# First block of a cross-attention kernel on one Trainium2 core: Wq loaded and split first, K and V products spread over slots 0 to 14

## The chip, the cores and the metric

The kernel runs on one core of one Trainium2 chip (trn2). Its time is the device time of one execution in microseconds (us), and a smaller time is better. The core has five engines, each with its own instruction queue that it works through in order: TensorE (PE in the rows, with its weight loads as PEld), VectorE (DVE), ScalarE (ACT), GpSimd (POOL) and SyncE (SP), which here only issues DMA transfers. They wait for each other on semaphores. Matrix products land in PSUM, eight banks of 128 x 512 fp32.

## What is computed

One transformer layer in fp32, two batches of 2048 tokens, width 512, with 16 heads of 32 over 128 context tokens per batch, and a feed-forward part of inner width 2048:

```python
x = x + xattn(layernorm(x), ctx, ctx, mask, Wq, bq, Wk, bk, Wv, bv, Wo, bo)
x = x + ffn(layernorm(x), W1, b1, W2, b2)      # relu

# xattn
qh, kh, vh = heads(q @ Wq.T + bq), heads(ctx @ Wk.T + bk), heads(ctx @ Wv.T + bv)
scores = where(mask == 0, -1e9, qh @ kh.T / sqrt(32))
out = (softmax(scores) @ vh) @ Wo.T + bo
```

## The kernel before

Attention comes first, the feed-forward part second; each takes roughly half of the time. In attention the 4096 tokens are eight blocks of 512 tokens (4 tiles of 128), alternating between the batches. The order of work on every engine is written out by hand: a block has 16 slots, slot u being one head (unit u), and the tables at the head of the program (`STEPS`, `X_SLOTS`, `PV_SLOTS`, `READS`, `STATS_SLOTS`) say what else TensorE and VectorE do in a slot. The first block (`blk.first`) has an extra load: the K and V projections of the context, which all later blocks use.

Matrix products with the weights Wq, Wo, W1 and W2 are made of three fp32r products each (`three`): each operand is split into a high part, rounded to fp32r, and a low part, the remainder; lo x hi, hi x lo and hi x hi are added up in PSUM. ScalarE makes the high part with a copy, VectorE or GpSimd the low part with a subtraction. K and V are made by plain fp32 products, which show as two MATMUL rows per instruction in the trace.

The beginning, in order. SP loads four tiles of x, the context, Wk, Wq, the first mask, Wv and the bias of V, then, as each tile of x is turned (`x_done`), the four tiles of the next block, Wo and the residual rows. VectorE makes layer-norm statistics (`count`, `mean`), GpSimd the reciprocal deviations (`rstds`), VectorE normalises (`normalise`). TensorE runs 52 warm-up transposes, then turns the four tiles (`x_turn`), makes three of the four K products (`k_product(0)` to `(2)`, one for each four heads), and then the first query projection, job "q0" of 12 fp32r matmuls in the order k by k, lo x hi, hi x lo, hi x hi. That job waits for all of Wq: three quarters are split by ScalarE (`wq_hi`) and VectorE (`wq_lo`), and the last quarter by GpSimd (`split`, semaphore `wq_split`). ScalarE copies the result out with its bias (`q_copy`), and `scores(blk, 0)` of block 0 begins.

Within a block: `scores(blk, c)` at slots 0, 4, 8 and 12 makes the scores of four heads, VectorE adds the mask and takes the maximum (`read_scores`), ScalarE does four exponentials per slot (`exps`), VectorE inverts the sums (`invert`), GpSimd scales (`scale`), TensorE turns the result three slots later (`turn`), ScalarE copies it out (`pT_out`), and TensorE multiplies by V (`p_v`) at slots 3, 7, 11 and 15. `projections` runs the steps of the query jobs "q" (heads groups 1 to 3) and "q0" (group 0 of the next block), and of the output jobs "o" of the block before, which block 0 has none of. Four tiles of the next block are turned at slots 2, 5, 9 and 10 (`x_turn`), and VectorE copies each out in two steps (`x_both`).

In block 0 of the kernel before, `KV_SLOTS` puts the last K product behind the projections of slot 0 and both V products, eight fp32 matmuls of 512 columns, into slot 1; VectorE takes them out (`k_out(3)`, `v_out(0)`, `v_out(1)`) in slots 1 and 2.

PSUM banks: 0 to 3 hold scores, 4 and 5 are a ring for turns, x and P V (`RING_BANK`), 6 and 7 hold the jobs (`JOB_BANK`).

## Time and profile before

| what | value |
|---|---|
| time, median of 3 runs (lowest, highest) | 1054.57 us (1051.95, 1056.94) |
| time of the profiled execution | 1051.59 us |
| its span, from the first to the last instruction | 1049.8 us |
| TensorE busy | 1022.5 us, 97% of the span |
| VectorE busy | 730.3 us, 70% |
| GpSimd busy | 655.7 us, 62% |
| ScalarE busy | 580.3 us, 55% |
| mean granted TensorE clock | 0.995 of full speed |

The time of the profiled execution is 1.8 us more than its span. The busy shares are averages over stages that differ: attention fills the first 0.4 of the span, and its first block starts with nothing loaded. Idle time counts only on the engine that the others wait for.

### The profile page before, as it was taken

To read this page: it belongs to the slowest core of one execution; us is meant where nothing else is said; L and a number is where in the kernel's file an instruction comes from. 1 tells how busy PE (TensorE), PEld (TensorE's weight loads), DVE (VectorE), ACT (ScalarE), POOL (GpSimd) and SP (SyncE) were. 2 spreads that over 40 slices of the span, in tenths; PEclk is the share of its full clock that TensorE was granted. 3 is DMA by queue.
4 is the path that set the end of the run, shared out by engine and by line. 5 is a ranking of instruction groups with operands and counts; after the bars stand their busy time and mean duration, and the time that the engine had idled before them with its cause. 6 is when DMAs were issued, how large, how long until landed. Compare 5 with 4: busy or idle time off the path is not lost.

```text
span 1049.8 us, 19005 instructions
## 1 busy us (share of the span) xinstructions
PE 1022.5 (97%) x5796; PEld 817.5 (78%) x5796; DVE 730.3 (70%) x2069; ACT 580.3 (55%) x1616; POOL 655.7 (62%) x586
## 2 busy tenths in 40 slices
PE   8889999999999889999999999999999999999998
PEld 7567777777777658888888888888888888888887
DVE  6678788788788777566696656777656769555554
ACT  2688888889898654344454343355344444434331
POOL 2475665666687577657497667566755658675630
PEclk9989999999999999999999999999999999999999
DMA  9112222222323333221145122117221115212102
GB/s 341 38 35 81 82 92 82 70 81 84 128 92 101 100 108 106 75 75 41 41 141 181 41 83 60 60 55 232 74 70 51 60 40 169 93 61 62 41 21 81
DMA packets 77961, 92.54 MB, mean 88 GB/s; under 512 B 5296, under 2 KB 42672, under 8 KB 77872
## 3 DMA queue, kind: packets, MB, share of 16 engines
q1 hardware_dynamic: 77440, 91.51, 27.3%
q8 instruction: 36, 0.59, 0.2%
q14 instruction: 53, 0.43, 0.1%
q10 hardware_dynamic: 432, 0.01, 0.0%
HBM read 74.72 MB, written 16.78 MB: 87 GB/s over the span
## 4 chain that ended last, share of the span: by engine, by line
PE 85%; DVE 7%; ACT 4%; issue 2%; POOL 1%; DMA 0%; SPq 0%; DVEq 0%; ACTq 0%; POOLq 0%
PE bank L589 25%; PE bank L591 25%; PE bank L590 24%; PE bank L647 3%; ACT sc L876 3%; PE bank L615 2%; PE bank L636 2%; PE bank L656 2%; DVE sc L1225 2%; DVE xT_lo L1119 1%; POOL x_raw L1480 1%; DVE oT_hi L1153 1%; DVE xn L1107 1%; PE bank L664 1%; ACT pT L869 1%
## 5 line engine op out<-in xcount | busy, mean ns | idle before, releaser
L1281 DVE TENSOR_TENSOR res<-bank,res 128x512 f32<-128x512 f32 x256 | 175.7, 689 | 159.6 <-PE bank L591 156.8
L1437 POOL TENSOR_TENSOR sc<-sc,row_inv 128x512 f32<-128x512 f32 x128 | 140.5, 1099 | 121.4 <-DVE row_inv L1214 121.0
L876 ACT ACTIVATE sc<-sc,neg_max 128x128 f32<-128x128 f32 x512 | 198.3, 394 | 6.3 <-DVE neg_max L1225 6.3
L961 ACT ACTIVATE part<-bank,b_col 128x512 f32<-128x512 f32 x128 | 88.1, 688 | 204.5 <-PE bank L591 204.3
L589 PE MATMUL bank<-w_hi,h_lo 128*128 128x512 f32 x512 | 199.6, 390 | 0.2
L591 PE MATMUL bank<-w_hi,h_hi 128*128 128x512 f32 x512 | 199.4, 389 | 0.0
L590 PE MATMUL bank<-w_lo,h_hi 128*128 128x512 f32 x512 | 199.2, 389 | 0.0
L589 PE MATMUL bank<-op_hi,a_lo 128*128 128x512 f32 x448 | 177.8, 397 | 2.6 <-DVE op_lo L1142 2.3
L591 PE MATMUL bank<-op_hi,a_hi 128*128 128x512 f32 x448 | 175.1, 391 | 0.0
L590 PE MATMUL bank<-op_lo,a_hi 128*128 128x512 f32 x448 | 175.0, 391 | 0.0
L1466 POOL TENSOR_TENSOR a_lo<-a_raw,a_hi 128x512 fp32r<-128x512 f32 x64 | 72.4, 1136 | 142.0 <-ACT a_hi L913 142.0
L975 ACT ACTIVATE h_hi<-part 128x512 fp32r<-128x512 f32 x128 | 81.0, 633 | 142.1 <-DVE part L1258 139.4
L1265 DVE SCALAR_TENSOR_TENSOR h_lo<-part,h_hi 128x512 fp32r<-128x512 f32 x128 | 113.1, 884 | 8.5 <-ACT h_hi L975 6.5
L1225 DVE CUSTOM_DVE_ANT_0 sc<-bank,mask_bias 128x128 f32<-128x128 f32 x512 | 114.7, 284 | 3.1 <-PE bank L636 2.7
L589 PEld LDWEIGHTS bank<-w_hi,h_lo 128*128 128x128 f32 x512 | 96.1, 188 | 21.2 <-issue 1.0
L591 PEld LDWEIGHTS bank<-w_hi,h_hi 128*128 128x128 f32 x512 | 96.1, 188 | 20.1
L590 PEld LDWEIGHTS bank<-w_lo,h_hi 128*128 128x128 f32 x512 | 96.1, 188 | 20.1
L1258 DVE TENSOR_TENSOR part<-bank,part 128x512 f32<-128x512 f32 x96 | 66.2, 689 | 57.1 <-ACT part L961 42.9
L869 ACT ACTIVATE pT<-bank 128x512 f32<-128x512 f32 x128 | 75.7, 592 | 51.5 <-PE bank L647 51.3
L589 PEld LDWEIGHTS bank<-op_hi,a_lo 128*128 128x128 f32 x448 | 84.4, 188 | 22.0 <-DVE op_lo L1142 4.4
L1472 POOL TENSOR_TENSOR w_lo<-w_raw,w_hi 128x512 fp32r<-128x512 f32 x64 | 93.3, 1459 | 11.2 <-ACT w_hi L987 11.2
L876 ACT ACTIVATION_READ_ACCUMULATOR sc<-sc,neg_max 128x1 f32 x512 | 99.0, 193 | 0.0
(80 smaller groups left out, 1861.1 us busy)
## 6 DMA issues: line engine op xcount, KB each, us to landing
a_raw<-in_w SPq DMA_DIRECT2D x64, 256.0 KB, 3.2
w_raw<-in_w SPq DMA_DIRECT2D x32, 512.0 KB, 3.5
xn<-in_x SPq DMA_DIRECT2D x32, 256.0 KB, 2.7
res<-in_x SPq DMA_DIRECT2D x32, 256.0 KB, 2.6
x_between<-res SPq DMA_DIRECT2D x32, 256.0 KB, 2.1
xn<-x_between SPq DMA_DIRECT2D x32, 256.0 KB, 3.5
res<-x_between SPq DMA_DIRECT2D x32, 256.0 KB, 4.1
out<-res SPq DMA_DIRECT2D x32, 256.0 KB, 2.5
```

The source lines that it names most:

```text
L589: pe.matmul(out_ap, a_lo, b_hi, start=start, stop=False, skip_group_check=goes_on)
L590: pe.matmul(out_ap, a_hi, b_lo, start=False, stop=False, skip_group_check=goes_on)
L591: return pe.matmul(out_ap, a_hi, b_hi, start=False, stop=stop, skip_group_check=goes_on)
L869: act.activation(pT[:, c % 2, j, :], RING_BANK[blk.ring("turn", slot - LAG) % 2][:, :], ACT.Copy).then_inc(pT_ready, 1)
L876: last = act.activation(sc[:, n, t, :], sc[:, n, t, :], ACT.Exp, bias=neg_max[:, n, t:t + 1], scale=-1.0, accum_out=row_sum[:, n, t:t + 1])
L961: act.activation(part[k][:], UP_BANK[X][:, :], ACT.Relu if k == 3 else ACT.Identity, bias=b1_col[:, m:m + 1]).then_inc(lifted, 1)
L975: act.activation(h_hi[p % 2][:, place, :], part[held][:], ACT.Copy if k == 2 else ACT.Relu).then_inc(h_hi_done, 1)
L1225: last = dve.tensor_tensor_reduce(sc[:, u % DEPTH, t, :], S_BANK[j][:, t * KEYS:(t + 1) * KEYS], mask_bias[:, blk.b, t, :], -1.0, 3.4e38, ...
L1265: dve.scalar_tensor_tensor(h_lo[p % 2][:, place, :], part[held][:], 0.0, h_hi[p % 2][:, place, :].bitcast(F32), ALU.max, ALU.subtract).the ...
L1281: dve.tensor_tensor(res_of(t), ACC_BANK[t % 4][:, :], res_of(t), ALU.add).then_inc(added, 1)
L1437: pool.tensor_tensor(sc[:, n], sc[:, n], row_inv[:, n, :].unsqueeze(2).to_broadcast([P, 4, KEYS]), ALU.mult).then_inc(scaled, 1)
L1472: pool.tensor_tensor(w2_lo[p % 2][:, m], w2_raw[:, m], w2_hi[p % 2][:, m].bitcast(F32), ALU.subtract).then_inc(w2_ready, 1)
```

## The change

The loads are put in another order. Wq comes right behind x, in four transfers of one quarter each with a semaphore of its own (`in_wq[k]`); then the context, then only the first 128 columns of Wk (head group 0), then the mask. The rest of Wk, Wv, and the bias of V move behind the next block's tiles of x. Wk gets another place in SBUF, next to Wq and Wo, since it now lives longer.

All four quarters of Wq are split by ScalarE and VectorE, and GpSimd's `split` goes. ScalarE makes `wq_hi` ahead of `x_hi`. VectorE makes the first two `wq_lo` ahead of `normalise`, the other two behind it. TensorE makes only K product 0 ahead of the first query job, and that job has its own order (`first_q`): for each k hi x hi and lo x hi, which need no low part of x, and at its end the four hi x lo.

The other products are put into block 0 by the table `KV_STEPS`: K 1 at slot 0, K 2 at 3, V 0 in two halves at 4 and 5, K 3 at 9, V 1 in two halves at 10 and 14. They use other banks, K 0 to 3 the banks 0, 4, 7, 6 and V both times bank 7, which is a job bank; hence new waits, `q_out` ahead of K 2, K 3 and V 1, `v_ready` ahead of query job 3 of block 0 and of job 1 of block 1, and `k_ready` ahead of the next "q0". VectorE takes each out in the slot behind it (`late`), and does two of the four statistics of the next block in slot 0.

```diff
-KV_SLOTS = {0: "k", 1: "v"}
+KV_STEPS = {0: ("k", 1, 0, 4), 3: ("k", 2, 0, 4), 4: ("v", 0, 0, 2), 5: ("v", 0, 2, 4), 9: ("k", 3, 0, 4),
+            10: ("v", 1, 0, 2), 14: ("v", 1, 2, 4)}
...
-        X_BANK, K_BANK, V_BANK = JOB_BANK + RING_BANK, bank[0:2] + RING_BANK, RING_BANK
+        X_BANK, K_BANK, V_BANK = RING_BANK + S_BANK[1:3], [bank[0], bank[4], bank[7], bank[6]], [bank[7], bank[7]]
...
+            for k in range(KC):
+                sp.dma_start(wq_raw[:, k, :], wqT[k * P:(k + 1) * P, :]).then_inc(in_wq[k], 16)
             sp.dma_start(ctx_raw[:], rows(ctxT)).then_inc(in_k, 16)
-            sp.dma_start(wk_raw[:], rows(wkT)).then_inc(in_k, 16)
-            sp.dma_start(wq_raw[:], rows(wqT)).then_inc(in_wq, 16)
+            sp.dma_start(wk_raw[:, :, :P], rows(wkT)[:, :, :P]).then_inc(in_k, 16)
             sp.dma_start(mask_sb[:, 0], mask_v[0, 0]).then_inc(in_mask[0], 16)
-            sp.dma_start(wv_raw[:], rows(wvT)).then_inc(in_v, 16)
-            sp.dma_start(bv_row[:], bv.to_broadcast([P, D])).then_inc(in_bv, 16)
...
+            sp.dma_start(wk_raw[:, :, P:], rows(wkT)[:, :, P:]).then_inc(in_wk, 16)
+            sp.dma_start(wv_raw[:], rows(wvT)).then_inc(in_v, 16)
+            sp.dma_start(bv_row[:], bv.to_broadcast([P, D])).then_inc(in_bv, 16)
...
+            def k_product(c):
+
+                pe.wait_ge(in_k if c == 0 else in_wk, 32 if c == 0 else 16)
+                if c == 2:
+                    pe.wait_ge(q_out, 2)
+                elif c == 3:
+                    pe.wait_ge(q_out, 3)
...
+            def v_steps(b, k0, k1):
+
+                if k0 == 0 and b == 0:
+                    pe.wait_ge(in_v, 16)
+                    pe.wait_ge(k_ready, 3)
+                elif k0 == 0:
+                    pe.wait_ge(q_out, 4)
...
+            def first_q(dst):
+
+                tok = slice(0, P)
+                pe.wait_ge(x_hi_done, TILES)
+                for k in range(KC):
+                    pe.wait_ge(wq_ready, k + 1)
+                    pe.matmul(dst[:, :], wq_hi[:, k, tok], xT_hi[0][:, k, :], start=(k == 0), stop=False)
+                    pe.matmul(dst[:, :], wq_lo[:, k, tok], xT_hi[0][:, k, :], start=False, stop=False)
+                pe.wait_ge(x_out, TILES)
+                for k in range(KC):
+                    last = pe.matmul(dst[:, :], wq_hi[:, k, tok], xT_lo[0][:, k, :], start=False, stop=(k == KC - 1))
+                last.then_inc(job_done, 1)
...
-            pe.wait_ge(in_k, 32)
             k_product(0)
-            k_product(1)
-            pe.wait_ge(x_out, TILES)
-            k_product(2)
-            pe.wait_ge(wq_ready, KC - 1)
-            pe.wait_ge(wq_split, 2)
-            job_steps(JOB_BANK[0], "q0", 0, 0, KC)
-            pe.wait_ge(k_ready, 2)
+            first_q(JOB_BANK[0])
+            pe.wait_ge(k_ready, 1)
...
+                    if blk.first and (kind, which, k0) == ("q", 3, 0):
+                        pe.wait_ge(v_ready, 1)
...
+            wq_lo_out(0)
+            wq_lo_out(1)
             for t in range(TILES):
                 normalise(t, 1)
+            wq_lo_out(2)
+            wq_lo_out(3)
...
-            pool.wait_ge(in_wq, 16)
-            split(wq_raw[:, KC - 1, :], wq_hi[:, KC - 1, :], wq_lo[:, KC - 1, :], wq_split, 0)
```

Three places in the order of instructions. First TensorE, from the end of the turned x to the first scores; in the kernel before (wk_raw is Wk, xT the turned x):

```order
L706 MATMUL bank<-ctx_raw,wk_raw 128x256 x12
L589 MATMUL bank<-xT_hi_65,wq_lo 128x512
L590 MATMUL bank<-xT_lo_66,wq_hi 128x512
L591 MATMUL bank<-xT_hi_65,wq_hi 128x512
...
L636 MATMUL bank<-kT,qT 128x128 [waits q_out,k_ready]
```

and in the changed kernel:

```order
L674 MATMUL bank<-ctx_raw,wk_raw 128x256 [waits in_k]
L674 MATMUL bank<-ctx_raw,wk_raw 128x256 x3
L725 MATMUL bank<-xT_hi_65,wq_hi 128x512 [waits wq_ready,x_hi_done]
L726 MATMUL bank<-xT_hi_65,wq_lo 128x512
...
L729 MATMUL bank<-xT_lo_66,wq_hi 128x512 [waits x_out]
L729 MATMUL bank<-xT_lo_66,wq_hi 128x512 x3
L638 MATMUL bank<-kT,qT 128x128 [waits q_out,k_ready]
```

Eight K matmuls have left this place, and the four matmuls with the low part of x stand last.

Second, VectorE between the layer-norm statistics and the first scores; before:

```order
L1107 TENSOR_SCALAR xn<-xn,mean_var,rstd 128x512 [waits rstd_ready,in_cols]
L1107 TENSOR_SCALAR xn<-xn,mean_var,rstd 128x512 [waits rstd_ready] x3
L1119 TENSOR_TENSOR xT_lo_66<-bank,xT_hi_65 128x4x128 [waits x_hi_done] x4
L1167 TENSOR_SCALAR kT<-bank,bk_col 128x256 [waits k_done]
L1177 TENSOR_TENSOR wq_lo<-wq_raw,wq_hi 128x512 [waits wq_hi_done] x3
L1167 TENSOR_SCALAR kT<-bank,bk_col 128x256 [waits k_done] x2
```

and in the changed kernel:

```order
L1198 TENSOR_TENSOR wq_lo<-wq_raw,wq_hi 128x512 [waits wq_hi_done,in_cols]
L1198 TENSOR_TENSOR wq_lo<-wq_raw,wq_hi 128x512 [waits wq_hi_done]
L1133 TENSOR_SCALAR xn<-xn,mean_var,rstd 128x512 [waits rstd_ready] x4
L1198 TENSOR_TENSOR wq_lo<-wq_raw,wq_hi 128x512 [waits wq_hi_done] x2
L1145 TENSOR_TENSOR xT_lo_66<-bank,xT_hi_65 128x4x128 [waits x_hi_done] x4
L1193 TENSOR_SCALAR kT<-bank,bk_col 128x256 [waits k_done]
```

The low parts of Wq went from behind the low part of x to in front of it, and are four instead of three.

Third, TensorE in slots 8 to 11 of block 0 of the changed kernel; of these rows the two with L674 and the two with L686 are new there, and the rest stands as before:

```order
L649 MATMUL bank<-ident,sc 128x128 [waits scaled,pT_ready]
L649 MATMUL bank<-ident,sc 128x128 x3
L674 MATMUL bank<-ctx_raw,wk_raw 128x256 [waits q_out,in_wk]
L674 MATMUL bank<-ctx_raw,wk_raw 128x256 x3
L649 MATMUL bank<-ident,sc 128x128 [waits scaled,oT_ready]
L649 MATMUL bank<-ident,sc 128x128 x3
L617 MATMUL bank<-ident,xn 128x128 [waits normed,pT_ready]
L617 MATMUL bank<-ident,xn 128x128 x3
L686 MATMUL bank<-wv_raw,ctx_raw 128x512 [waits q_out]
L686 MATMUL bank<-wv_raw,ctx_raw 128x512
```

Before, these slots held only scores, turns and one P V product; K 3 and the first half of V 1 are now between them.

## Rows read from the trace of the kernel before

**Rows 1.** Windows: length, busy PE PEld DVE ACT POOL, clock, DMA share, GB/s.

```profile
0.00:67.56 67.56, 57.49 (x396) 42.68 (x397) 46.39 (x201) 37.89 (x146) 30.98 (x37) 0.95 0.46 157
67.56:1049.80 982.24, 965.02 (x5400) 774.81 (x5400) 683.88 (x1869) 542.44 (x1471) 624.73 (x550) 1.00 0.26 83
...
21.68:37.98 16.30, 16.30 (x88) 10.86 (x88) 8.25 (x44) 5.42 (x25) 3.67 (x5) 1.00 0.39 134
37.98:46.56 8.58, 7.43 (x74) 5.46 (x73) 6.47 (x41) 8.47 (x36) 4.27 (x4) 1.00 0.14 48
46.56:58.38 11.82, 7.95 (x68) 4.72 (x64) 9.24 (x46) 11.18 (x48) 10.38 (x12) 0.71 0.16 46
58.38:67.56 9.18, 7.12 (x72) 5.00 (x69) 7.44 (x43) 7.12 (x29) 6.06 (x6) 1.00 0.10 29
```

**Rows 2.** Timeline of TensorE, first products and first scores: start, length, what.

```profile
10.03 2.03 PE L615 MATMUL bank<-ident,xn 128*128 128x128 f32 x16
11.89 5.35 PE L706 MATMUL bank<-ctx_raw,wk_raw 128*128 128x256 f32 x24
17.69 0.50 PE L589 MATMUL bank<-xT_hi,wq_lo 128*128 128x512 f32 x1 [0.46 <-DVE wq_lo L1177]
...
21.68 1.17 PE L636 MATMUL bank<-kT,qT 32*128 32x128 f32 x32 [0.94 <-ACT qT L884]
```

**Rows 3.** Timeline of VectorE ahead of the first scores.

```profile
7.74 0.18 DVE L1103 BATCH_NORM_AGGREGATE mean_var<-stats 128x2 f32<-128x6 f32 x1
9.42 1.92 DVE L1107 TENSOR_SCALAR xn<-xn,mean_var,rstd 128x512 f32<-128x512 f32 x4 [1.50 <-POOL rstd L1420]
11.35 2.48 DVE L1119 TENSOR_TENSOR xT_lo<-bank,xT_hi 128x512 fp32r<-128x512 f32 x4
14.25 0.69 DVE L1177 TENSOR_TENSOR wq_lo<-wq_raw,wq_hi 128x512 fp32r<-128x512 f32 x1
14.86 1.76 DVE L1177 TENSOR_TENSOR wq_lo<-wq_raw,wq_hi 128x512 fp32r<-128x512 f32 x1
16.55 1.09 DVE L1177 TENSOR_TENSOR wq_lo<-wq_raw,wq_hi 128x512 fp32r<-128x512 f32 x1
```

**Rows 4.** Timeline of GpSimd and ScalarE in the same stretch.

```profile
14.35 1.73 POOL L1413 TENSOR_TENSOR wq_lo<-wq_raw,wq_hi 128x512 fp32r<-128x512 f32 x1
16.16 2.26 POOL L1430 TENSOR_SCALAR mask_bias<-mask_sb 128x512 f32<-128x512 int32 x1
13.59 1.67 ACT L890 ACTIVATE wq_hi<-wq_raw 128x512 fp32r<-128x512 f32 x3 [0.80 <-DMA wq_raw<-in_wqT]
```

**Rows 5.** DMA issues of the first 80 us: size, microseconds from issue to landing.

```profile
wk_raw<-in_wkT SPq DMA_DIRECT2D x1, 1024.0 KB, 7.7
wq_raw<-in_wqT SPq DMA_DIRECT2D x1, 1024.0 KB, 9.9
```

**Rows 6.** Issue queue of SyncE: start and length of the issue.

```profile
3.08 0.51 SPq L446 DMA_DIRECT2D wk_raw<-in_wkT  x1
3.63 0.63 SPq L447 DMA_DIRECT2D wq_raw<-in_wqT  x1
```

**Rows 7.** Critical chain, its piece on the two V products: start, length.

```profile
27.54 6.87 PE bank L664 x16
```

**Rows 8.** Timeline of TensorE in block 0: three waits and two P V products.

```profile
41.33 0.66 PE L615 MATMUL bank<-ident,xn 128*128 128x128 f32 x4 [1.15 <-ACT pT L869]
45.56 1.07 PE L656 MATMUL bank<-pT,v_sb 128*32 128x512 f32 x8
53.96 1.12 PE L615 MATMUL bank<-ident,xn 128*128 128x128 f32 x4 [0.73 <-DVE xT_lo L1119]
56.58 1.87 PE L656 MATMUL bank<-pT,v_sb 128*32 128x512 f32 x8 [0.66 <-DVE xT_lo L1119]
64.78 0.63 PE L647 MATMUL bank<-ident,sc 128*128 128x128 f32 x4 [0.96 <-POOL sc L1437]
```

**Rows 9.** Window of TensorE alone: length, busy, granted clock, DMA share, GB/s.

```profile
52.00:58.00 6.00, 4.50 (x20) 0.50 0.28 83
```

## What the changed kernel will do, and why

> **What bounds the kernel now.** I read the windows first. TensorE is busy for 965.0 of the 982.2 us behind 67.56 us, so from there on its own work sets the end; in the first 67.56 us it is busy for only 57.5, and its clock averages 0.95 [rows 1]. The change touches no instruction behind the first block except one wait. So I treat the 982.2 us as fixed and ask one question: when do the first scores of block 1 start, which is at 67.56 us now? The time of the profiled execution is 1.8 us more than its span, and I keep that too.
>
> Next I read the timeline of TensorE. The beginning runs until the first scores at 21.68 us: x is turned from 10.03 on, three K products take 5.35 us, then there is a wait of 0.46 us for the low part of Wq, and the first query job starts at 17.69 [rows 2]. From the job's start to the first scores it is 3.99 us (12 matmuls, ScalarE's copy and two hand-overs). Block 0 then takes 45.88 us, in four stretches of four slots: 16.30, 8.58, 11.82 and 9.18 [rows 1]. In the first TensorE never stops; in the other three it is busy for 7.43, 7.95 and 7.12 us. So the block has all its extra work in its first stretch, and idle time in the other three, where ScalarE and VectorE set the pace.
>
> **The change, part A: the start of the first scores.** In the old order VectorE makes the three low parts of Wq only behind the low part of x, from 14.25 us on, and the second of them takes 1.76 us and the third 1.09 where the first takes 0.69 [rows 3]. GpSimd was subtracting its own quarter of Wq from 14.35 to 16.08 and making the mask from 16.16 on [rows 4], so I take 0.69 as the price of one alone, with 0.62 from start to start (the first started at 14.25, the second at 14.86).
>
> When Wq lands: Wk, 1 MB, lands at 3.08 + 7.7 = 10.8 us, and Wq, the next MB, at 3.63 + 9.9 = 13.5 [rows 5, 6], thus 2.7 us per MB. In front of Wk's end lie 2.5 MB, and so x (1 MB) ends near 10.8 - 1.5 x 2.7 = 6.75. In the new order the quarters of Wq follow: about 7.4, 8.1, 8.8 and 9.5 us, the context at 10.8, the first 128 columns of Wk at 11.5 to 12 (0.25 MB in shorter pieces). ScalarE's high part takes 0.56 each (1.67 for three [rows 4]), so they are there at 8.0, 8.7, 9.4 and 10.1.
>
> VectorE is done with the statistics at 7.92, and its normalising waits until 9.42 for the reciprocals [rows 3]. The two low parts fit into that wait: 8.1 to 8.7 and 8.8 to 9.45. Their cover is 1.50 us of idle VectorE; if a quarter lands a microsecond late the cover is gone and x is turned that much later. Normalising then runs from 9.45 to 11.4, the other two low parts to 12.6, the low part of x (2.48 us) to 15.1.
>
> TensorE: x turned at 12.0, as now (11.89 is the next start). K product 0 is 8 of the 24 rows, 1.78 us, to 13.8. The first eight matmuls of the job need only Wq and the high part of x, which are there; they are two thirds of a job of about 3 us (what 3.99 leaves without ScalarE's copy and the hand-overs), and end at 15.8, behind the low part of x at 15.1. So nothing waits, and the first scores start at 13.8 + 3.99 = 17.8 us: **3.9 us earlier**. GpSimd's mask (now last ready at 16.16 + 2.26 = 18.4) starts when the mask lands, 12.5, and is ready at 14.8, before the first scores end at 18.9. The loads that SP now issues behind the next block's x (rest of Wk, Wv) add 1 + 0.75 + 1 MB behind about 13 us: by 2.7 us per MB the rest of Wk lands near 17.5 to 18 and is wanted at about 19.7, Wv near 20.5 and is wanted at about 30.
>
> At this place the Trainium skill would argue against four transfers for Wq. Its page "DMA: Bandwidth & Descriptors", section "Bandwidth", says to batch transfers to 1 MiB or more, since smaller ones stay below the peak. Taken as a slowdown of the four quarters it is the second rival below. The trace has 2.7 us per MB only for 1 MB pieces in the rows I use.
>
> **Part B: block 0.** Eight K rows more must go into it (K 1 and K 2 instead of none; K 3 stays in the block): 2 x 1.78 = 3.56 us. The V work is the same, 6.87 us for 16 rows [rows 7], but it leaves the stretch where TensorE never stops.
> - Stretch 1: 16.30 - 6.87 + 1.78 = 11.2 us (K 1 and K 2 instead of K 3).
> - Stretch 2: V 0 comes in, 3.44, the wait of 1.15 us for ScalarE goes [rows 8], since V 0 stands in front of it: 8.58 + 3.44 - 1.15 = 10.9. A new wait: query job 3 uses bank 7, and so waits until VectorE has taken V 0 out, one turn of x behind the last V matmul. The nearest row is a 128x512 pass of VectorE, 0.69, with hand-overs: 0.9, bounds 0 and 1.5. I take 11.7.
> - Stretch 3: this one has slack, and half its loss is the clock. From 52 to 58 us the granted clock is 0.50, that is 1.2 GHz instead of 2.4 [rows 9], after a stretch in which TensorE was mostly waiting; the P V product takes 1.87 us there against 1.07 [rows 8], and one turn of x 1.12 against 0.66. K 3 (1.78) and half of V 1 (1.72) come in. At full clock its own work is scores 1.1, four turns and two turns of x at 0.45, P V 1.0: 4.8, and 8.3 with the new. Lower bound 9.7, VectorE's busy 9.24 plus one K copy of 0.48; upper bound 11.82 + 3.5 = 15.3, if nothing overlaps. The waits that I expect to stay are the two on the low part of x [rows 8], since the second of two turns of x is still one slot behind the first. At half clock they read 0.73 and 0.66; at full clock the VectorE work behind them is unchanged, and they grow to about 1.4 each: 8.3 + 2.8 = 11.1. If the clock falls again, 11.8. I take 11.2.
> - Stretch 4: half of V 1 comes in just in front of the turn that now waits 0.96 us for GpSimd [rows 8]: 9.18 + 1.72 - 0.96 = 9.9.
>
> Sum: 11.2 + 11.7 + 11.2 + 9.9 = 44.0 us against 45.88, **1.9 us less** though 3.56 us of work came in. Block 1 starts at 17.8 + 44.0 = 61.8 us instead of 67.56: 5.8 us. Everything else on the list is hidden: GpSimd's `split` (1.73 us of it the subtraction [rows 4]) stood on no path but that of VectorE's slower neighbours; the two statistics moved to slot 0 take VectorE about 2 x (0.69 + 0.18) us (a pass of 512 columns and an aggregate [rows 3]) in a stretch where it is busy for 8.25 of 16.30 [rows 1]; without that cover they would cost their 1.7 us. The waits in later blocks (`v_ready`, `k_ready`) are met 10 us ahead.
>
> In the profiled execution's own terms that is 1051.6 - 5.8 = 1045.8 us. It was 3 us below the median of its runs, 1054.57; I forecast the median, **1054.57 - 5.8 = 1048.8 us**.
>
> **The rivals.**
> 1. *The gain of the block is not there.* Stretch 3 is paced by ScalarE (11.18 busy of 11.82 [rows 1]) and VectorE, and K 3 and V 1 stand in front of turns on which both wait. If half of the 3.5 us adds to the 11.82, it is 13.5, and the total gain 3.5 us: 1051.1. For it speaks that ScalarE looks full; against it that ScalarE is busy for only 37.9 of the first 67.56 us [rows 1], so the new V and K products mostly give it time to run ahead. Chance 0.2.
> 2. *The quarters of Wq land late.* The four tiles of x, also 256 KB each, may come at a slower pace than 2.7 us per MB. At 1.2 us for each quarter the last lands at 11.6, the context at 12.9 and Wk at 13.6; K 0, which stands ahead of the job, ends at 15.4 and the scores start at 19.4. The two low parts in front of normalising end at 10.4. Total gain 4.2 us, 1050.4. Chance 0.12.
> 3. *The mask and the low parts of Wq get into each other's way.* Beside GpSimd's mask the third low part took 1.09 us instead of 0.69 [rows 3, 4]. If the mask lands by 12 the fourth does so too: 0.4 us, and the low part of x has 0.6 us of slack, so nothing. If VectorE stood until the mask is made, at 14.6, the low part of x would end at 17.1, the job at 18.2, and the scores would start 1.4 us later than I say: gain 4.4, 1050.2. The Trainium skill's page "SBUF — State Buffer" has this second case as its rule, a VectorE instruction with two SBUF inputs and a GpSimd one that reads SBUF exclude each other for a whole instruction. Row two of the three (1.76 beside GpSimd's subtraction) looks like it, row three does not. Chance 0.06.
> 4. *The clock falls for good, slower.* TensorE fell to 1.2 GHz after the waits of slots 8 to 10. If it falls in the new stretch 3 and stays there through stretch 4, whose new work is dense, then the 8.3 and 8.8 us of work of the two (7.12 + 1.72 in the last) take twice as long: 17.1 more, less some 5 of waits that it swallows, 12 in all, and 6 more than the gain: 1060.8. It decides from about 6 us of TensorE work at half clock beyond what the old kernel has. Against it: the old kernel was back at full clock by the scores at 58.38. Chance 0.04.
> 5. *Better than forecast.* No fall of the clock, and the waits in stretches 2 and 3 close up to VectorE's 9.7: 2.4 us more, 1046.4. Chance 0.18.
>
> **How the numbers follow.** The forecast has 0.4. A change of 0.5% is 5.3 us, about what a measurement of this kernel can tell from none. The forecast of 5.8 lies just beyond it, with three runs of the old kernel 5 us apart, so 0.27 of its 0.4 counts as faster, the rest as the same; rival 5 is faster; rivals 1 to 3 are mostly the same, with 0.08 of 0.38 beyond the bound by the spread. Faster 0.53, same 0.42, slower 0.05. The range reaches from rival 5 with the spread of a median, 1045.4, to rival 1 with it, 1052.8.
>
> **What the new profile would show.** First scores at 17.8 us (rival 2: 19.4, and a wait for a DMA ahead of the K product; rival 3: 19.2, and a low part of Wq of 2 us). Low parts of Wq of 0.69 us, two of them before 9.5. Scores of the four heads groups and of block 1 at 17.8, 29.0, 40.7, 51.9 and 61.8. No wait for the rest of Wk. A wait of 0.9 us ahead of query job 3. The stretch behind block 1's first scores as long as now, 982.2 us. I would be wrong if that last one moved by more than a microsecond, or if stretch 3 took over 13.

## The result, and the profile after

The changed kernel takes **1047.28 us** (median of 6 runs, 1045.09 to 1047.50), and the kernel before took 1055.61 in its six (1051.95 to 1057.54). The ratio is **0.9933, with a 95% interval of 0.9913 to 0.9952**: faster by 0.67%, about 7 us (the two medians are 8.3 apart), where 5.8 were forecast. The time lies in the range and 1.5 us below the forecast of 1048.8. Its profiled execution took 1047.3 us, 4.3 less than that of before. So the two profiles show less of a gain than the medians; where that comes from is a question of its own below.

The page of the changed kernel: its span, and busy time with share and instructions of each engine.

```profile
span 1045.5 us, 19011 instructions
PE 1020.8 (98%) x5796; PEld 816.9 (78%) x5796; DVE 730.7 (70%) x2070; ACT 581.8 (56%) x1617; POOL 654.2 (63%) x584
```

The windows of the changed kernel, over the beginning with block 0 and over block 0's four stretches (answering to [rows 1]; columns: length, busy time and instructions of PE, PEld, DVE, ACT, POOL, granted clock, DMA share, GB/s).

```profile
0.00:63.50 63.50, 56.16 (x396) 42.03 (x397) 45.41 (x202) 38.95 (x147) 29.46 (x36) 0.97 0.50 167
17.64:29.78 12.14, 11.63 (x81) 9.18 (x81) 8.98 (x45) 5.41 (x25) 4.58 (x5) 1.00 1.02 364
29.78:41.35 11.57, 10.96 (x82) 6.97 (x81) 7.05 (x42) 8.99 (x37) 3.96 (x4) 1.00 0.16 49
41.35:52.82 11.47, 9.47 (x81) 5.96 (x77) 9.30 (x47) 10.78 (x48) 9.50 (x10) 0.92 0.15 47
52.82:63.50 10.68, 9.31 (x76) 6.52 (x73) 8.07 (x44) 7.21 (x29) 7.01 (x7) 0.93 0.09 25
```

The reader sees three things. Block 0 starts 4.04 us earlier (17.64 instead of 21.68) and block 1 also 4.04 us earlier (63.52, below, instead of 67.56): block 0 takes **45.88 us, exactly as before**. Its work has been levelled, from 16.30, 8.58, 11.82 and 9.18 us to 12.14, 11.57, 11.47 and 10.70. And the clock is not at full in the last two stretches. Behind block 1's first scores 1045.5 - 63.52 = 982.0 us are left, against 982.2.

The timeline of TensorE in the beginning (answering to [rows 2]; start, duration, line, operation, tiles, count, idle time in front and its releaser).

```profile
10.20 2.02 PE L617 MATMUL bank<-ident,xn 128*128 128x128 f32 x16 [0.32 <-DVE xn L1133]
12.05 1.89 PE L674 MATMUL bank<-ctx_raw,wk_raw 128*128 128x256 f32 x8
13.60 0.58 PE L725 MATMUL bank<-xT_hi,wq_hi 128*128 128x512 f32 x1
...
15.63 1.08 PE L729 MATMUL bank<-xT_lo,wq_hi 128*128 128x512 f32 x4
17.64 1.17 PE L638 MATMUL bank<-kT,qT 32*128 32x128 f32 x32 [0.93 <-ACT qT L910]
```

K product 0 and the whole query job run without a wait. The timeline of VectorE (answering to [rows 3]), and behind it the rows of ScalarE, GpSimd and SyncE (to [rows 4, 6]):

```profile
7.99 1.29 DVE L1198 TENSOR_TENSOR wq_lo<-wq_raw,wq_hi 128x512 fp32r<-128x512 f32 x2 [0.31 <-ACT wq_hi L914]
9.59 1.91 DVE L1133 TENSOR_SCALAR xn<-xn,mean_var,rstd 128x512 f32<-128x512 f32 x4 [0.32 <-POOL rstd L1448]
11.43 1.28 DVE L1198 TENSOR_TENSOR wq_lo<-wq_raw,wq_hi 128x512 fp32r<-128x512 f32 x2
12.63 2.47 DVE L1145 TENSOR_TENSOR xT_lo<-bank,xT_hi 128x512 fp32r<-128x512 f32 x4
7.25 2.65 ACT L914 ACTIVATE wq_hi<-wq_raw 128x512 fp32r<-128x512 f32 x4 [3.81 <-DMA wq_raw<-in_wqT]
8.04 1.52 POOL L1448 TENSOR_TENSOR rstd<-rstd,minus_half 128x4 f32<-128x4 f32 x1
12.65 1.94 POOL L1458 TENSOR_SCALAR mask_bias<-mask_sb 128x512 f32<-128x512 int32 x1 [3.10 <-DMA mask_sb<-in_mask]
12.69 0.43 SPq L455 DMA_DIRECT2D wk_raw<-in_wkT  x1
```

Two low parts of Wq stand inside VectorE's wait for the reciprocals, two behind the normalising, 0.64 us each, and the mask, which waits for its load, begins as the last of them ends. The DMA issues of the first 30 us (to [rows 5]; KB each, median us from issue to landing):

```profile
wq_raw<-in_wqT SPq DMA_DIRECT2D x4, 256.0 KB, 4.9
wk_raw<-in_wkT SPq DMA_DIRECT2D x1, 768.0 KB, 7.2
```

The rest of Wk thus lands at 12.69 + 7.2 = 19.9 us. What waits in block 0 in the changed kernel (answering to [rows 8]):

```profile
19.91 1.99 PE L674 MATMUL bank<-ctx_raw,wk_raw 128*128 128x256 f32 x8 [0.18 <-DMA wk_raw<-in_wkT]
25.66 0.63 PE L617 MATMUL bank<-ident,xn 128*128 128x128 f32 x4 [0.32 <-DVE xn L1133]
36.51 0.50 PE L591 MATMUL bank<-xT_hi,wq_lo 128*128 128x512 f32 x1 [0.61 <-DVE v_sb L1218]
48.72 0.66 PE L617 MATMUL bank<-ident,xn 128*128 128x128 f32 x4 [0.86 <-DVE xT_lo L1145]
50.95 1.93 PE L662 MATMUL bank<-pT,v_sb 128*32 128x512 f32 x8 [1.14 <-DVE xT_lo L1145]
52.82 1.86 PE L638 MATMUL bank<-kT,qT 32*128 32x128 f32 x32
63.52 1.17 PE L638 MATMUL bank<-kT,qT 32*128 32x128 f32 x32 [1.04 <-ACT qT L910]
```

The P V product takes 1.93 us and the scores 1.86 (1.17 in every other stretch): TensorE is at its lower level of 1.2 GHz, as these windows of TensorE alone show (busy, granted clock, DMA share, GB/s). Before, that was from 52 to 58 us [rows 9].

```profile
51.00:52.00 1.00, 1.00 (x8) 0.50 0.39 150
52.00:54.00 2.00, 2.00 (x28) 0.50 0.03 8
```

### The profile page after: what moved, and what is told of

Same layout as the page of the kernel before. It is cut to its first block, busy times and chain, and to the rows that moved or that the text cites. A ratio compares the mean times of both kernels' runs of the same rounds, so it can differ in the third digit from the quotient of the medians.

```text
span 1045.5 us, 19011 instructions
## 1 busy us (share of the span) xinstructions
PE 1020.8 (98%) x5796; PEld 816.9 (78%) x5796; DVE 730.7 (70%) x2070; ACT 581.8 (56%) x1617; POOL 654.2 (63%) x584
## 4 chain that ended last, share of the span: by engine, by line
PE 86%; DVE 6%; ACT 3%; issue 3%; POOL 1%; DMA 0%; DVEq 0%; SPq 0%; ACTq 0%; POOLq 0%
PE bank L591 25%; PE bank L593 25%; PE bank L592 25%; PE bank L649 4%; PE bank L638 2%; PE bank L617 2%; ACT sc L902 2%; PE bank L662 2%; DVE sc L1255 2%; POOL x_raw L1508 1%; DVE xn L1133 1%; DVE oT_hi L1179 1%; DVE stats L1123 1%; DVE xT_lo L1145 0%; DVE xT_hi L1138 0%
## 5 line engine op out<-in xcount | busy, mean ns | idle before, releaser
L1500 POOL TENSOR_TENSOR w_lo<-w_raw,w_hi 128x512 fp32r<-128x512 f32 x64 | 93.2, 1458 | 11.2 <-ACT w_hi L1013 11.2
```

Source lines behind the costliest of these rows:

```text
L1500: pool.tensor_tensor(w2_lo[p % 2][:, m], w2_raw[:, m], w2_hi[p % 2][:, m].bitcast(F32), ALU.subtract).then_inc(w2_ready, 1)
```

## The experiments

Eleven runs followed, four, four and three in a group; each group shared a chip and runs of the kernel before. Ratios are to the kernel before of the same group, with 95% intervals. The code cuts are against the changed kernel, except where an old kernel's waits are filled.

**The kernel before, unchanged.**

> The kernel before, unchanged, against itself. The profiled execution of before was 1051.59 us, 4 us under the median of its six runs (1055.61), while the six runs of the changed kernel lie within 2.4 us. Theory 1 (the clock): the old kernel's long idle stretch in slots 8 to 11 lets the clock fall for a length that differs from run to run; then its runs spread by some 5 us again, the slow ones with a lower mean clock (0.990 against 0.995), and the extra 3 us of the median's gain belong to block 0. Theory 2 (the profile of before was only a lucky draw of noise all over the kernel): the spread is the same but the mean clock does not go with it, or the changed kernel shows the same spread too. Ratio expected 1.000.

1.0005 (0.9986 to 1.0023). Its profile has first scores at 21.40 and block 1 at 68.24 us: block 0 takes 46.84 here, with 45.88 in the trace before, and the half clock now lasts into the scores of slot 12 (2.06 us instead of 1.17). One profile of this kernel is thus good to about a microsecond in block 0. Behind block 1's first scores it has 984.1 us, where the trace before has 982.2. The difference goes with the clock from 376 to 400 us, where attention goes over into the feed-forward part (windows of TensorE, first of the trace before, then of this one):

```profile
376.00:400.00 24.00, 21.43 (x86) 0.93 0.52 167
```

```profile
376.00:400.00 24.00, 20.42 (x76) 0.86 0.51 165
```

Its runs spread over 7 us, and the spread goes with the mean granted clock of the run. All 75 runs of the kernel before in the three groups, and the 12 of the changed kernel:

```
mean granted clock    0.990   0.993   0.994   0.995   0.996   0.997   0.998   1.000
before: runs             12      13      17      19       2      12       -       -
before: median us    1057.0  1055.2  1053.6  1052.4  1053.1  1051.7       -       -
changed: runs             -       -       -       1       1       5       4       1
changed: median us        -       -       -  1048.9  1046.9  1047.3  1045.8  1045.3
```

The execution that was profiled ahead of the prediction had 0.995, in the faster half. At an equal clock of 0.997 the two kernels are 4.4 us apart, near the 4.3 of the two profiles; on the one chip of the three groups on which the changed kernel itself ran it is 3.5 us, at 0.997 and at 0.995, with few runs each. The rest of the gain in the medians goes with the changed kernel being seldom at a lower clock. That is no matter of the chip alone: on the chips of the first two groups 34 of the 58 runs of the kernel before were below 0.995, and none of the 24 of the four kernels there that have both parts of the change (Wq in one transfer, the filled new kernel, and the two with V 1 in slot 11).

**The new beginning alone.** K 1, K 2, K 3 and both V products stand in slots 0 and 1, in banks of the ring, as K 3 and V did before.

```diff
-KV_STEPS = {0: ("k", 1, 0, 4), 3: ("k", 2, 0, 4), 4: ("v", 0, 0, 2), ...
+KV_STEPS = {0: (("k", 1, 0, 4), ("k", 2, 0, 4)), 1: (("k", 3, 0, 4), ("v", 0, 0, 4), ("v", 1, 0, 4))}
-        ..., [bank[0], bank[4], bank[7], bank[6]], [bank[7], bank[7]]
+        ..., [bank[0], bank[4], bank[5], bank[4]], [bank[5], bank[4]]
```

> Only the new beginning: Wq loaded first in four quarters and split by ScalarE and VectorE, the job's new order, K product 0 alone in front of it; the other K products and both V products stand together in slots 0 and 1, in ring banks. Theory 1 (the two parts need each other): K products 1 and 2 stood in front in a time when TensorE waited for Wq anyway, and now stand in the stretch that never stops. First scores at 17.7 us as in the changed kernel, stretch 1 at 16.3 + 3.6 = 19.9 us, the later three as before (8.6, 11.8, 9.2), block 1 at 67.1 us: 0.5 us less than before, ratio 0.9995. Theory 2 (the parts add up): the whole 4 us of the start stay, block 1 at 63.5 us, ratio 0.996.

0.9989 (0.9975 to 1.0004), 1052.1 us: about a sixth of the gain of the whole change, and not clear of none. Its timeline, scores of head groups 0 and 1 and of block 1:

```profile
17.47 1.17 PE L637 MATMUL bank<-kT,qT 32*128 32x128 f32 x32 [0.93 <-ACT qT L906]
...
37.23 1.17 PE L637 MATMUL bank<-kT,qT 32*128 32x128 f32 x32
...
67.79 1.17 PE L637 MATMUL bank<-kT,qT 32*128 32x128 f32 x32 [1.05 <-ACT qT L906]
```

The start is 4.2 us earlier, and stretch 1, where TensorE never stops, takes 19.76 us instead of 16.30: the 3.46 more is the price of K 1 and K 2 (two at 1.73). Work that had stood in a wait for Wq now stands on the path. Block 1 was expected at 67.1 us and started at 67.79, since in this execution, as in the one of the kernel before above, the half clock lasted into the scores of slot 12 (2.09 us); against that one's 68.24 it is 0.45 us earlier.

**The spreading alone.** Loads and splits in the old order (GpSimd splits the last quarter again), and everything else as in the changed kernel, K 1 and K 2 in slots 0 and 3 included. The one place in TensorE's order:

```diff
-            first_q(JOB_BANK[0])
+            pe.wait_ge(x_out, TILES)
+            pe.wait_ge(wq_ready, KC - 1)
+            pe.wait_ge(wq_split, 2)
+            job_steps(JOB_BANK[0], "q0", 0, 0, KC)
```

> Only the spreading: loads, splits and the order of the first job as in the kernel before (GpSimd splits the last quarter of Wq), but K products 1 and 2 leave the beginning and K and V are spread over slots 0 to 14 as in the changed kernel. Theory 1 (the two parts need each other): the first scores stay at about 21.7 us, since the job waits for Wq and not for the K products, block 0 takes 45.9 us as in the changed kernel's trace, so block 1 starts at 67.6 us: nothing gained in the profile, ratio 1.000. Theory 2 (the prediction's block term): block 0 takes 44.0 us, block 1 at 65.7, ratio 0.998. Theory 3 (the spreading steadies the clock, and that is the part of the median's gain that the two profiles do not show): ratio 0.997 or less though the profile's block 1 starts near 67.6 us.

1.0000 (0.9990 to 1.0010), 1052.61 us. TensorE's timeline in the beginning, and its windows:

```profile
12.20 1.89 PE L674 MATMUL bank<-ctx_raw,wk_raw 128*128 128x256 f32 x8
18.28 0.76 PE L591 MATMUL bank<-xT_hi,wq_lo 128*128 128x512 f32 x1 [4.19 <-DVE wq_lo L1201]
...
24.67 1.17 PE L638 MATMUL bank<-kT,qT 32*128 32x128 f32 x32 [0.94 <-ACT qT L913]
...
32.68 0.63 PE L617 MATMUL bank<-ident,xn 128*128 128x128 f32 x4 [0.77 <-DVE xn L1136]
...
68.99 1.17 PE L638 MATMUL bank<-kT,qT 32*128 32x128 f32 x32 [1.04 <-ACT qT L913]
```

```profile
14.00:16.00 2.00, 0.09 (x1) 1.00 1.06 388
16.00:18.00 2.00, 0.00 (x0) 0.88 1.05 386
18.00:20.00 2.00, 1.72 (x4) 0.50 1.05 385
```

Without K 1 and K 2 TensorE stands idle for 4.19 us in front of the query job, its clock falls to 1.2 GHz, the job runs at that level, and the first scores start at 24.67 instead of 21.68: 3.0 us that the expectation did not have. From the job's start to the scores it is 6.39 us instead of 3.99, so 2.4 of them are the clock; the other 0.6 came from Wq, which landed 0.6 us later in this execution. The two K products had been free, and had kept the clock up too. Block 0 itself takes 44.32 us, 1.6 less than before, and not the 45.9 that was expected: it kept its full clock. So the two parts need each other: alone they bring 0.11% and nothing, together 0.6 to 0.7%.

**Wq in one transfer.**

```diff
-            for k in range(KC):
-                sp.dma_start(wq_raw[:, k, :], wqT[k * P:(k + 1) * P, :]).then_inc(in_wq[k], 16)
+            sp.dma_start(wq_raw[:], rows(wqT)).then_inc(in_wq[0], 16)
```

> The changed kernel with Wq in one transfer of 1 MB instead of four of 256 KB. Theory 1 (quarters let the splitting start early): the whole of Wq lands at 9.5 us where its first quarter landed at 7.2; VectorE's two low parts in front of normalising end at 11.4 instead of 9.3, normalising starts 1.8 us later, first scores at 19.5 instead of 17.6 us, ratio to before 0.995 instead of 0.993. Theory 2 (small transfers are slower, which the Trainium skill's page on DMA has as a rule): the one transfer lands clearly earlier than the last quarter did, by 8.5 us, and the first scores come at 18.5 us or less.

0.9953 (0.9939 to 0.9967), 1048.02 us. Its DMA row, and the timelines of ScalarE and TensorE:

```profile
wq_raw<-in_wqT SPq DMA_DIRECT2D x1, 1024.0 KB, 7.3
```

```profile
9.91 2.19 ACT L913 ACTIVATE wq_hi<-wq_raw 128x512 fp32r<-128x512 f32 x4 [6.48 <-DMA wq_raw<-in_wqT]
12.46 3.27 PE L616 MATMUL bank<-ident,xn 128*128 128x128 f32 x16 [3.35 <-DVE xn L1132]
...
21.15 1.17 PE L637 MATMUL bank<-kT,qT 32*128 32x128 f32 x32 [0.93 <-ACT qT L909]
```

In one piece Wq lands 2.8 us behind the last tile of x, at 9.9, and in four pieces 2.7 us behind it, at 9.2. The page "DMA: Bandwidth & Descriptors" of the Trainium skill, section "Bandwidth", asks for 1 MiB and more per transfer; here that size gained nothing in landing time, and it cost the early start of the consumers. The first scores start 3.5 us later than with four pieces, where 1.9 were expected. Not all of that is the size of the transfer: x itself landed 0.6 us later in this execution (7.1 instead of 6.5), and 1.25 us is again the clock, since after 3.35 us without work TensorE turns x at a granted clock of 0.50, in 3.27 us instead of 2.02. This execution kept full clock in block 0 (44.32 us), so block 1 starts at 65.47, 2.0 us later than in the changed kernel's profile.

**Filling the old kernel's waits in block 0.** 43 dummy transposes into a free bank, which nothing reads, in slots 9 to 11 (6, 25 and 12; the first place is shown).

```diff
+            def fill(n):
+                for _ in range(n):
+                    pe.transpose(JOB_BANK[0][:, 0:P], ident[:, :], ident[:, :])
...
+                    if blk.first and u == 9:
+                        pe.wait_ge(q_out, 3)
+                        fill(6)
```

> The kernel before with 43 dummy transposes of TensorE in block 0 (6 at slot 9, 25 at slot 10, 12 at slot 11), put ahead of the instructions that wait there, into a job bank that is idle; nothing else is changed. Theory 1 (the clock costs block 0 of the old kernel time, for a length that differs from run to run): TensorE stays at 2.4 GHz through block 0, the P V product of slot 11 takes 1.07 us instead of 1.87, block 1 starts 0.5 to 1.5 us earlier than at 67.56, no run of it has the mean clock of 0.990 that 8 of 41 runs of before had with spans 5 us longer, and the median falls by 1.5 to 3 us: ratio 0.9975. Theory 2 (the long runs come from elsewhere, such as the hand-over to the feed-forward part, where both kernels drop too): the same share of 0.990 runs, ratio 0.9995 to 1.001.

1.0005 (0.9990 to 1.0021), although the P V product of slot 11 takes 1.07 us instead of 1.87 and block 0 takes 44.79 us, 1.1 less. What its profile has and that of before has not is one pause of TensorE (its waits from 420 to 1040 us: waited for, total, times, longest; the windows of this kernel and then of before):

```profile
PE bank L590 <- issue: 3.0, 1, 3.0
```

```profile
420.00:1040.00 620.00, 616.91 (x2765) 1.00 0.25 77
```

```profile
420.00:1040.00 620.00, 619.83 (x2777) 1.00 0.25 78
```

At 703.77 us TensorE stood for 2.96 us with nothing in the profile to wait for. No other trace of this case has such a gap behind 62 us. It would eat the gain. One profile doesn't show that all twelve runs have it, though their times fit that: on this chip the four at a mean clock of 0.995 took 1056.9 us (median), and the four of the kernel before at 0.995 took 1053.2. So the question was put again with 10 wider matmuls (256 columns each) at the same places.

```diff
+                    pe.matmul(JOB_BANK[0][:, 0:B * KEYS], ident[:, :], kT[:, 0], start=True, stop=True)
```

> The kernel before with its waits in slots 9 to 11 filled by 10 dummy fp32 matmuls of 256 columns instead of 43 transposes. The kernel with 43 kept its clock in block 0 and started block 1 at 66.56 us, but its trace has one gap of 3.0 us in the feed-forward part in which TensorE waited for nothing that the profile shows, and its runs at a clock of 0.998 were no faster than runs of before at 0.994. Theory 1 (that gap came with the 33 more instructions, and the clock is worth its price): no such gap, block 1 at 66.6 us, no run at 0.990, median 1.5 to 3 us under before, ratio 0.998. Theory 2 (keeping the clock in block 0 gives the old kernel nothing): ratio 1.000 or more without such a gap.

0.9979 (0.9968 to 0.9990), 1050.33 us. Its P V product of slot 11, and its window at the hand-over to the feed-forward part:

```profile
56.42 1.06 PE L656 MATMUL bank<-pT,v_sb 128*32 128x512 f32 x8
```

```profile
376.00:400.00 24.00, 20.70 (x77) 0.86 0.51 165
```

There is no pause, and block 0 takes 66.60 - 21.81 = 44.8 us. All 12 of its runs had a mean clock of 0.997 or more, of the kernel before on this chip only 4 of 17. **Keeping the clock up in block 0 is worth 0.21%, 2.2 us, to the old kernel by the times.** The profiled execution doesn't show it: it took 1052.2 us, because the part behind block 1's first scores was 983.8 us long, with the low clock at the hand-over.

**Filling the new kernel's waits.** 17 such transposes:

```diff
+                        if blk.first and u == 10:
+                            pe.wait_ge(k_ready, GROUPS)
+                            fill(7)
...
+                    if blk.first and u == 11:
+                        fill(10)
```

> The changed kernel with 17 dummy transposes (7 at slot 10, 10 at slot 11) in the two waits that it has left in the third stretch. Theory 1: the clock no longer falls at 51 us; the P V product takes 1.07 us instead of 1.93 and the scores 1.17 instead of 1.86, block 1 starts at 62.0 us instead of 63.5, ratio to before 0.9945 less the gain of the changed kernel itself, that is 1.4 us under it. Theory 2 (the waits grow by what the products shrink, since VectorE sets the pace): block 1 at 63.3 us or later.

0.9928 (0.9907 to 0.9948), 1046.73 us: first scores at 17.54, block 1 at 61.86. Its block 0 takes 44.32 us, 1.56 less than in the changed kernel's profile. The next run has the same 44.3 us without any filling, so this measures the clock, and the filling itself is not shown to gain anything.

**The changed kernel again.**

> The changed kernel, unchanged, on the same chip as the other two of this group. Block 1 at 63.5 us or, where the clock does not fall, at 62.0; ratio to before 0.993 by the first measurement, 0.996 if the two profiles alone (1045.5 against 1049.8 us) say what the change gives.

0.9943 (0.9924 to 0.9961), 1046.73 us. In this execution the clock stayed up by itself, as the windows of TensorE over the four stretches show:

```profile
18.14:30.27 12.13, 11.48 (x80) 1.00 1.01 355
30.27:41.84 11.57, 10.96 (x81) 1.00 0.14 41
41.84:52.44 10.60, 8.61 (x80) 1.00 0.15 49
52.44:62.45 10.01, 8.64 (x76) 1.00 0.10 29
```

12.13 + 11.57 + 10.60 + 10.01 = 44.31 us. Stretches 1 and 2 are as in the first profile to 0.01 us; 3 and 4 are 0.87 and 0.69 shorter. So the fall of the clock costs the changed kernel 1.6 us, in some executions and not in all. The first scores start at 18.14 here, since x was turned half a microsecond later, at 10.71: GpSimd's two instructions for the reciprocals took 0.69 and 1.34 us, where the kernel before has 0.20 and 1.02.

**The second half of V 1 in slot 11 instead of 14.**

```diff
-            10: ("v", 1, 0, 2), 14: ("v", 1, 2, 4)}
+            10: ("v", 1, 0, 2), 11: ("v", 1, 2, 4)}
```

> The changed kernel with the second half of V 1 at slot 11 instead of slot 14, in front of the turn. It stands where TensorE waits 1.14 us ahead of the P V product. Theory 1 (work in the wait keeps the clock and is free): the third stretch gets at most 0.3 us longer or, with the clock kept, 0.6 us shorter, the fourth loses 1.72 us and gets back a wait of about 1 us; block 1 at 61.5 us instead of 63.5. Theory 2 (it only moves work, and the turn in slot 11 comes 1.7 us late for ScalarE): block 1 within 0.5 us of 63.5.

0.9917 (0.9895 to 0.9938), 1044.92 us: 17.53 to 61.52 us, block 0 in 43.99, at full clock.

**Both halves of V 1 behind the turn of x in slots 10 and 11**, not in front of it.

> As the kernel with V 1's second half at slot 11, but in slots 10 and 11 the V matmuls stand behind the turn of the scores, so that ScalarE gets the turn earlier and the V matmuls lie in the two waits for the low part of x. Theory 1 (these waits end the third stretch): another 0.5 us less than that kernel, block 1 at 61.0 us. Theory 2 (the turns are not what is waited for): the same as that kernel within 0.3 us.

0.9916 (0.9896 to 0.9936), 1046.05 us. Block 0 takes 44.02 us (18.10 to 62.12), the same as with the half in front, and not the 0.5 us less of the first theory: on which side of the turn the V work stands makes no difference in these two profiles.

**V 1 in slot 11, and all four statistics of the next block back in front of block 0.**

```diff
-            for t in range(TILES // 2):
+            for t in range(TILES):
```

> The kernel with V 1's second half at slot 11, and besides all four layer-norm statistics of the next block in front of the first scores, as in the kernel before, not two of them in slot 0. Theory 1 (the two statistics in slot 0 make the reciprocals late, and TensorE's 0.3 to 0.8 us wait for the normalised x in slot 2 comes from there): that wait goes, VectorE reads the first scores 0.3 us later, block 1 at 61.2 us instead of 61.5. Theory 2 (the later read costs as much as the wait): 61.5 us or later.

0.9929 (0.9910 to 0.9947), 1045.48 us, against 0.9943 for the changed kernel on the same chip. The scores of head groups 0 and 1 and of block 1:

```profile
17.45 1.17 PE L638 MATMUL bank<-kT,qT 32*128 32x128 f32 x32 [0.94 <-ACT qT L910]
...
28.84 1.18 PE L638 MATMUL bank<-kT,qT 32*128 32x128 f32 x32
...
60.73 1.17 PE L638 MATMUL bank<-kT,qT 32*128 32x128 f32 x32 [1.04 <-ACT qT L910]
```

Stretch 1 takes 11.39 us, where the run with V 1 in slot 11 and the statistics in slot 0 has 12.13 (17.53 to 29.66), and the wait of slot 2 for `xn` is gone. Block 0 takes 43.28 us, the shortest of all (the part behind it was one of the long ones, 983.6 us). These versions have the lowest times, but their intervals overlap that of the changed kernel: a gain over it of 1 us lies in the traces and is not established by the times.

## Why the prediction was right, and where it missed

**The bound** held. The **fixed rest** came out at 982.0 us against 982.2, within the microsecond that was named, but partly by luck, for it is not fixed. In eight of the thirteen traces it is 981.4 to 982.2 us (the one with the pause counted without it), and there the clock from 376 to 400 us is 0.93 or 1.00. In the other five, old and new kernels among them, it is 983.6 to 984.3 us, and there the clock is 0.86. The same program, the kernel before, gave 982.2 and 984.1.

**Part A, the start**, held nearly step by step. The last of the four high parts of Wq was done at 7.25 + 2.65 = 9.9 us (10.1 forecast); two low parts stood in VectorE's wait (7.99 to 9.28), x was turned by about 12.05, the low part of x was done at 15.1, the mask was ready at 14.6 (14.8), and the scores started at 17.64 (17.8). Rival 2, late quarters, did not come: 2.7 us for the four together, as for 1 MB in one piece. Nor did rival 3: the last low part ended at 12.7, where the mask began. What the prediction put at nothing is the effect on GpSimd: its reciprocal took 1.52 us beside the low parts of Wq, instead of 1.02, and normalising started at 9.59 instead of 9.45. In the second profile of the changed kernel this cost more, and the scores started at 18.14.

The Trainium skill's page "SBUF — State Buffer", section "Who interferes with whom", has a VectorE instruction with two SBUF inputs and a GpSimd instruction that reads SBUF exclude each other, so that the later one stops until the earlier one is done. The trace agrees at most in part: VectorE did not stop, with 0.64 us for each low part, and GpSimd's instruction took 0.50 us longer.

**Part B, block 0**, is where it missed: 44.0 us forecast, 45.88 in the first profile, 44.3 in those without the fall of the clock. Term by term:
- Stretch 1, 11.2 forecast, 12.14 measured: the term mis-sized most. The step that failed is the two statistics in slot 0, entered as hidden under VectorE's idle time. They weren't: they made the reciprocals and `xn` late, and TensorE waited for `xn` ahead of the turn of slot 2 (at 25.66 us). The two runs that differ in them alone price them at 12.13 - 11.39 = 0.7 us. Average idle time of an engine is no cover for a step that stands ahead of a due one in the same queue. A second step missed without a cost: there was to be no wait for the rest of Wk, and it landed at 19.9 instead of 17.5 to 18, for from 10 to 16 us the DMA engines moved 245 to 281 GB/s, below the 364 of the whole stretch behind. But the spreading alone, which has Wk early, takes 12.12 us for this stretch too and waits 0.77 us for `xn` instead of 0.32, so the wait for Wk only took from the wait for `xn`. The price of 1.78 us for a K product held: 1.73 each in the run of the new beginning alone. (The two are 16 rows, not the eight that the prediction names. The 1.99 and 1.89 us that the timeline has for them overlap the matmuls behind.)
- Stretch 2, 11.7 forecast, 11.57 measured; the new wait for `v_sb` is 0.61 instead of 0.9.
- Stretch 3, 11.2 forecast: 10.60 at full clock (11.1) and 11.47 with the fall (11.8). The waits on the low part of x are there, 0.86 and 1.14, shorter than the 1.4 each. Rival 1, which had half of the new work added, did not come, nor rival 4: where the clock fell, it cost 1.6 us and was back within stretch 4. Rival 5 came in part: no fall of the clock in some executions, but stretch 3 at 10.60 us and not 9.7.
- Stretch 4, 9.9 forecast: 10.01 at full clock, and 10.70 with the fall. The forecast ended the half clock with stretch 3, but it reaches into the scores of slot 12.

Before and after are equal at 45.88 us by chance, as both have some half clock. At full clock throughout, block 0 takes 44.8 us in the old order (the two filled kernels) and 44.3 in the new one. So the levelling is worth 0.5 us, with the 3.5 us of K work brought in, and the kept clock 1.1 us.

So 1.9 us of the 5.8 were absent from the first profile, 0.9 by stretch 1 and 0.8 by stretch 4, with 0.3 in stretch 3 and 0.1 the other way in stretch 2. Against these the start gained 0.2 more, and the rest of the kernel 0.3: the profiled execution took 1047.3 us where 1045.8 stood for it.

**Why the median went further than the profile.** The forecast subtracted 5.8 us from the median and took the distance of the profile to it, 3 us, as constant. It isn't: the runs of before reach down to a clock of 0.990, and those at 0.990 took 5.3 us more than those at 0.997. None of the changed kernel's 12 was below 0.995. The filled old kernel, with 0.9979, shows that about 2 us of this kind can be had by block 0's clock alone; the rest is argued from how time and clock go together, and no run isolates it. Another 1.0 us is the median of before itself, 1054.57 in the three runs that the forecast had and 1055.61 in six. The size of the forecast is thus right partly by luck: it has too much from block 0's work and nothing from the clock that the changed kernel keeps.

**What the prediction took as two separate gains**, 3.9 us for the start and 1.9 for the block, are not. The start alone brings its 4.2 us and gives 3.5 of them back to K 1 and K 2, and the block alone loses 2.4 us at the start to the clock. That the K products filled the wait for Wq stood in the rows of before, and the prediction did not ask what each part would be without the other.

**Open** is where the runs of before at 0.990 lose their time, since none of them was profiled. Block 0 and the hand-over at 376 to 400 us are two places: the profile with both at their longest (block 0 in 46.84 us, the rest in 984.1) has a mean clock of 0.994. What decides whether the clock falls at the hand-over is not known either; it fell to 0.86 in traces of the old order and of the new. Open too is why one filled kernel paused for 2.96 us at 703.77.

## What to carry to other kernels

Before work is taken out of a wait, ask what the wait then is: products that filled an unavoidable wait were free and kept the clock up, and moving them pays only together with what makes the wait go. Level work into waits in the stretches with slack, and price it by the engine's queue order there and not by its average idle time. Compare a profile's granted clock with that of the timed runs before its time is scaled to their median, and take a part of the kernel as fixed only to what it differs by in two traces of the same program.

## What was not expected of the hardware

- An idle stretch of 4.19 us, or of 3.35, put TensorE to 1.2 GHz, and the work behind it ran at that level: 16 turns in 3.27 us instead of 2.02. In block 0 shorter waits (0.86 and 1.14 us in slots 10 and 11 of the changed kernel) ended at half clock in one execution and at full clock in another of the same program.
- The part behind block 1's first scores, nearly the same work in all kernels, took either 981.4 to 982.2 or 983.6 to 984.3 us. The longer time went with a granted clock of 0.86 from 376 to 400 us, the shorter with 0.93 or 1.00.
- Four queued transfers of 256 KB landed in the same time as one of 1 MB, 2.7 and 2.8 us behind the last tile of x.
- Dummy matmuls in a wait made the kernel faster, by 0.21%, when they were 10; with 43 small ones nothing was gained, and the profile has one pause of 2.96 us far behind them.
